# Four quads to a filter piece in place of two, in the second attention of a fused transformer kernel

### What does this kernel compute?

```python
Q, K = x_text @ Wq, x_vision @ Wk               # 4 heads of 32
scores = ...                                     # (b, h, 64, 64)
topv, topi = jax.lax.top_k(scores, 32)           # keep 32 of 64, softmax over those
attn_mean = attn.mean(axis=1)
c_t = attn_mean @ (x_vision @ Wv)
x = layernorm(x_text) * g + b
scale_in, shift_in = split(c_t @ W_film_in + b_film_in)
x = x * (1 + gate * scale_in) + gate * shift_in
y = s4d(x)        # per channel, a causal convolution along the 64 tokens
scale_out, shift_out = split(c_t @ W_film_out + b_film_out)
y = y * (1 + gate * scale_out) + gate * shift_out
xt = x_text + y
xt = xt + gelu(layernorm(xt) @ W1 + b1) @ W2 + b2
out = layernorm(xt)
```

### Which lines change?

A filter piece takes the tiles of four quads (16 columns to a matmul) in place of two (8 columns), so there are 8 pieces in place of 16. All parts behind the filter run four steps later, and the pipeline has four steps more. The rings `hq`, `ut` and `xc` grow from 6, 4, 4 to 8, 6, 8 quads. The buffer `total` (the sum ahead of the last norm) has one copy in place of two, and `second(q)` waits for `weigh(q-1)` in place of `weigh(q-2)`.

```diff
@@ -1240,9 +1240,9 @@
 
 
 HALVES = 2 * QUADS
-CHUNK = 2
+CHUNK = 4
 FRONT = (("h", 0), ("q", 0), ("q", 1)), (("q", 2), ("q", 3), ("c", 0))
-FIRST_STEP, LAST_STEP = -3, HALVES + 13
+FIRST_STEP, LAST_STEP = -3, HALVES + 17
 
 
 def half_there(x):
@@ -1259,7 +1259,7 @@
     return q if (x - start) % 2 == 0 and quad_there(q) else None
 
 
-FILM_OUT, FILTERED, TURNED, BACK, SECOND, LAST = 7, 8, 9, 10, 11, 12
+FILM_OUT, FILTERED, TURNED, BACK, SECOND, LAST = 11, 12, 13, 14, 15, 16
 
 
 def filter_piece(x):
@@ -1311,7 +1311,7 @@
     scale = float(1 / np.sqrt(DH1).astype(np.float32))
     GROUPS = 8
     GONE = -2.0 ** 127
-    HQ, UT, XC, CT, RE = 6, 4, 4, 3, 3
+    HQ, UT, XC, CT, RE = 8, 6, 8, 3, 3
     RB, DB = 3, 3
     rnum, dnum = evicted_by_scalar(), read_by_vector()
     with ExitStack() as stack:
@@ -1360,7 +1360,7 @@
         nq = m.sb("nq", (P, 2, QT, D))
         nt = m.sb("nt", (P, QN))
         hid = m.sb("hid", (P, 4, QN))
-        total = m.sb("total", (P, 2, QT, D))
+        total = m.sb("total", (P, QT, D))
         stats1, stats2 = (m.sb(n, (P, 2, QT, 6)) for n in ("stats1", "stats2"))
         mv1, mv2 = (m.sb(n, (P, 2, QT, 2)) for n in ("mv1", "mv2"))
         nbf, nbl = (m.sb(n, (P, 2, QT, 1)) for n in ("nbf", "nbl"))
@@ -1710,8 +1710,8 @@
             def last_norm(q):
                 u = q % 2
                 act.wait_ge(last_rstd, q + 1)
-                t = total[:, u, :, :]
-                apply(t, [total[:, u, k, :] for k in range(QT)], mv2[:, u, :, 1:2], nbl[:, u, :, :]).then_inc(last_ready, 1)
+                t = total[:, :, :]
+                apply(t, [total[:, k, :] for k in range(QT)], mv2[:, u, :, 1:2], nbl[:, u, :, :]).then_inc(last_ready, 1)
 
             def body(x):
                 piece = filter_piece(x)
@@ -1811,7 +1811,7 @@
 
             def weigh(q):
                 pool.wait_ge(last_ready, q + 1)
-                n = total[:, q % 2, :, :]
+                n = total[:, :, :]
                 st.then(pool.tensor_tensor(n, n, g.wide[:, 3:4, :].to_broadcast([P, QT, D]), ALU.mult))
                 st.then(pool.tensor_tensor(n, n, g.wide[:, 4:5, :].to_broadcast([P, QT, D]), ALU.add))
                 xs = g.xq(q).rearrange("p (t d) -> p t d", d=D)
@@ -1936,14 +1936,14 @@
                 n = dnum("back", q)
                 dve.wait_ge(d_ready, n + 1)
                 dve.wait_ge(resid_ready, q + 1)
-                wait(dve, x_ready, q - 1)
-                dve.tensor_tensor(total[:, q % 2, :, :], dring[n % DB][:, :].rearrange("p (t d) -> p t d", d=D),
+                wait(dve, x_ready, q)
+                dve.tensor_tensor(total[:, :, :], dring[n % DB][:, :].rearrange("p (t d) -> p t d", d=D),
                                   xq[:, q % 2, :, :], ALU.add).then_inc(d_used, 1)
 
             def last_stats_of(q):
                 dve.wait_ge(d_used, dnum("back", q) + 1)
                 for t in range(QT):
-                    last = dve.bn_stats(stats2[:, q % 2, t, :], total[:, q % 2, t, :])
+                    last = dve.bn_stats(stats2[:, q % 2, t, :], total[:, t, :])
                 st.done(last)
                 at["last", q] = st.n
 
```

### Where does the old version spend its time?

How to read it: one execution, slowest core, us unless ns; L and a number is a source line. 1 busy time by engine, 2 the same in 40 slices (tenths; PEclk the granted TensorE clock), 3 DMA queues, 4 the chain that set the end, 5 groups by cost and what they waited for, 6 DMA issues and landing times. The chain is left out here.

```text
span 1484.2 us, 33968 instructions
## 1 busy us (share of the span) xinstructions
PE 1193.3 (80%) x12415; PEld 829.7 (56%) x12415; DVE 1039.1 (70%) x4876; ACT 804.2 (54%) x1499; POOL 468.4 (32%) x672
## 2 busy tenths in 40 slices
PE   1878999999996396659586788988888888888855
PEld 0456666666664342213473466766666666676633
DVE  1488666666668687979665986969696969684226
ACT  1455555556553157959444444666666666655441
POOL 0122233232322100000005533446464646453260
PEclk9999999999998599879896656879788878777876
DMA  7000000000000530000000720200010101000000
GB/s 196 26 15 25 15 25 16 15 27 14 27 15 1 69 45 0 0 0 0 1 11 6 93 39 2 56 2 20 2 27 2 27 2 33 3 10 8 16 27 6
DMA packets 66867, 34.22 MB, mean 23 GB/s; under 512 B 38635, under 2 KB 62645, under 8 KB 66709
## 3 DMA queue, kind: packets, MB, share of 16 engines
q1 hardware_dynamic: 66708, 32.14, 10.5%
HBM read 23.55 MB, written 8.59 MB: 22 GB/s over the span
## 5 line engine op out<-in xcount | busy, mean ns | idle before, releaser
L2016 DVE MATCH_REPLACE8 sa_rest<-sa_m,sa_rest 128x64 f32<-128x64 f32 x768 | 150.4, 209 | 0.0
L834 DVE TENSOR_TENSOR at_sd<-at_s,at_mk 128x512 f32<-128x512 f32 x64 | 44.2, 690 | 122.2 <-PE at_s L684 121.9
L783 POOL TENSOR_TENSOR at_pr<-at_sd,at_sm 128x512 f32<-128x512 f32 x64 | 67.1, 1049 | 181.8 <-DVE at_sm L845 181.8
L2014 DVE MAX8 sa_m<-sa_rest 128x8 f32<-128x64 f32 x768 | 106.0, 210 | 0.4
L1787 POOL TENSOR_TENSOR sa_rest<-sa_so,sa_rest 128x512 f32<-128x512 f32 x32 | 40.6, 1269 | 189.4 <-ACT sa_rest L1651 100.6
L1544 PE MATMUL sa_ring<-sa_xc,mix_tb 64*64 64x8 f32 x4096 | 89.5, 224 | 9.5 <-issue 9.5
L752 ACT COPY at_pts<-at_pt 128x512 f32<-128x512 f32 x64 | 37.5, 586 | 105.9 <-PE at_pt L692 105.8
L1544 PEld LDWEIGHTS sa_ring<-sa_xc,mix_tb 64*64 64x64 f32 x4096 | 87.1, 175 | 13.8 <-issue 12.1
L1566 PE MATMUL sa_d<-g_w,sa_hid 128*128 128x128 f32 x512 | 73.7, 312 | 18.6 <-DVE sa_xq L1913 16.1
L684 PEld LDWEIGHTS at_s<-at_kt,at_qt 64*64 64x64 f32 x2048 | 65.5, 136 | 37.8 <-ACT at_vq L666 11.7
L1566 PEld LDWEIGHTS sa_d<-g_w,sa_hid 128*128 128x128 f32 x512 | 71.5, 226 | 26.5 <-issue 21.3
(11 more groups left out here) (305 smaller groups left out, 3181.3 us busy)
## 6 DMA issues: line engine op xcount, KB each, us to landing
at_mk<-mask_rows SPq DMA_DIRECT2D x16, 256.0 KB, 3.8
skewed_taps<-g_taps_sb SPq DMA_DIRECT2D x1, 4096.0 KB, 32.4
mix_tb<-skewed_taps SPq DMA_DIRECT2D x16, 256.0 KB, 6.9
out<-g_x SPq DMA_DIRECT2D x16, 256.0 KB, 2.6
at_ctxn<-in_ctx SPq DMA_DIRECT2D x16, 192.0 KB, 2.7
sa_ctxn<-in_ctx SPq DMA_DIRECT2D x16, 192.0 KB
g_x<-in_x SPq DMA_DIRECT2D x2, 512.0 KB, 6.1
mix_wgu<-in_L_ffn_gate_up_proj SPq DMA_DIRECT2D x1, 1024.0 KB
```

Source lines behind the costliest of these rows:

```text
L783: pool.tensor_tensor(pr[:, t % 2, :, :], sd[:, n % DEEP, :, :], sm[:, n % DEEP, :].unsqueeze(2).to_broadcast([P, 8, SEQ]), ALU.mult).then_ ...
L2014: last = dve.max(m8[:, par, k, k8, :], src[:, k, :])
L2016: last = dve.match_replace(r[:, k, :], m8[:, par, k, k8, :], src[:, k, :], GONE)
```

### How fast was the old version?

| what | value |
|---|---|
| time, median of 3 (lowest, highest) | 1481.48 us (1481.24, 1484.86) |
| profiled execution, its own time | 1486.08 us |
| its span | 1484.2 us |
| busy PE / PE weight loads | 1193.3 us (80%) / 829.7 us (56%) |
| busy DVE / ACT / POOL | 1039.1 (70%) / 804.2 (54%) / 468.4 us (32%) |
| mean granted TensorE clock | 0.851 |
| DVE L2016 MATCH_REPLACE8, 768 of them | 150.4 us |
| DVE L2014 MAX8, 768 of them | 106.0 us |
| DVE L1905 second modulation, scale, 32 of them | 12.0 us, idle before 80.4 us, mostly for ACT sa_xc L1684 |
| first and last matmul of the filter (L1544) | at 886.2 and 1404.2 us |

### Faster or slower?

Change in run time: -0.76%.

The changed kernel takes 1470.43 us (median of 13 runs, 1460.95 to 1478.24); the kernel before took 1483.88 us in the runs beside it (13 runs, 1474.72 to 1487.34). The ratio is 0.9924 with a 95% interval of 0.99 to 0.9948: faster by 0.8%, about 11 us. The forecast was 1464 us.

The account below looks back on a forecast made before the run. TensorE was taken to bound stretches with filter pieces, VectorE those without. Terms -50 + 14 + 13 + 10 gave -13 us; with the first judged rather larger, the forecast was 1464 us, 1438 to 1486 eight times in ten.

Parts of the forecast that it names:

- Eight pieces fewer: Filter on TensorE: each piece holds it 6.2 us, paid mostly by matmul and weight-load count; eight fewer remove about 50 us.
- growth of the eight that stay: Remaining filter pieces: 0.8 us more each for matmuls and 0.9 us for the three larger copies, +14 us.
- Two more quads in the drain: After the last selection: two more quads at 12.6 us each, half of 25 us returning from crowded steps, +13 us.
- The single sum: second(q) waits for weigh(q-1): about 1.3 us stall in each of nine quads under selection, some in drain, +10 us.
- The idle VectorE says the first term is rather larger: Filter stretches: VectorE's idle time means eight fewer pieces save rather more than 50 us, hence 1464 us.
- The way to the other side: Single total chains VectorE, GpSimd, ScalarE: 4 us stall for each of 16 quads, near 1492 us; slower given 0.17.

### Why was the forecast right?

The forecast was a gain, 1464 us in place of 1481, within 1438 to 1486; the kernel takes 1470.43 us, 0.76% less than before (0.5 to 1.0%). **The main cause is the one forecast: a filter piece is paid by its count of matmuls and weight loads, so half as many pieces halve the filter's time on TensorE (89.5 to 44.75 us busy). With the wider pieces alone, everything else as in the changed kernel, the time falls by 26 us (1496.93 to 1470.43), and by 22 us (1482.52 to 1459.91) where the sum ahead of the last norm, `total`, keeps its two copies. The single copy takes 10 us of that back, and the later steps cost nothing measurable.** The size came out partly by luck: two terms of the sum were wrong by some 10 us each, in opposite directions. Below, the drain is the time after GpSimd's last product with the selected weights. Term by term:

- *Eight pieces fewer, -50 us, and growth of the eight that stay, +14 us: -36 us in all.* The mechanism was right and the size too large: 22 to 26 us were gained, some 3 us for each piece taken away and not 6.2 less the growth. The matmuls did not grow at all (25.4 ns to a record at the lower clock for 8 and for 16 columns), the copies by 1.3 us to a piece where 0.9 was forecast. Up to the last selection the gain was near the forecast (33.8 us less with one copy of the sum, 39.1 with two). What the term lacked is the end: a chunk of four quads has to wait for its filter as a whole, and the last one does so when nothing is left to select. That gave back 6.5 to 11.5 us. That the gain is TensorE's time and not VectorE's waits for the filter is borne out by the later steps alone: they took these waits away (80.0 us) and the time stayed.
- *Two more quads in the drain, +25 us, of which half comes back: +13 us.* This term was mis-sized: nothing measurable is left of it. With the later steps and the longer rings alone, at the old width of a piece, the kernel takes 1.0007 of the time before (0.9982 to 1.0032): the drain grew by 17.0 us, where 25 were forecast, and the time up to the last selection fell by 20.5 us. A quad costs 11.35 us in that drain rather than 12.6, and a wait of 21.6 us for the filter, which the drain had before, is gone from it. Whether two quads' late parts simply take as long under the selection as in the drain, or the slack toward the filter paid for them, these runs do not tell apart.
- *The single sum, +10 us.* It costs 12 us alone (1.0081 of the kernel before, 1.0051 to 1.011), 10 us within the changed kernel and 14 us beside the later steps. The working behind the +10 was loose: 5.7 less 4.5 us is 1.2 and not 1.3 us, and nine such stalls make 11 us already, before any stall in the drain. The mechanism is in the trace: on GpSimd the last operations on quad q-1 (`weigh`) come behind the reciprocal standard deviations of the same step, and VectorE may write the single copy only after them. VectorE stands eight times under the selection, 18.0 us in all, 2.2 us each rather than 1.3, because `norm_in` also stands ahead on GpSimd (6.8 us from the means to the end of `weigh` in place of 5.7). The drain, where some stall was forecast, pays 1.5 to 1.8 us with the change's other parts all absent or all present, and 6.8 us with the later steps but narrow pieces: mostly VectorE waits as long there for TensorE if it need not wait for GpSimd.
- *"The idle VectorE says the first term is rather larger", which moved the forecast from -13 to -17 us.* This step failed. Idle time of VectorE in filter stretches was no measure: with the later steps alone its whole 80 us of waiting for filtered tokens went, the time stayed the same, and the waiting stood before instructions that need GpSimd's product (58.5 to 108.0 us) and TensorE's feed-forward (24.7 to 44.3 us). Without this step the sum would have given about 1468 us.
- *The way to the other side, a stall of 4 us for each of 16 quads and 1492 us.* VectorE's waits for `weigh` come to 50.3 us in 13 stalls, 3.9 us each, but that mean mixes 2.2 us under the selection with 6.5 us in the drain, and the long ones in the drain cost little. The two kernels that pay for the single sum without wider pieces are the ones that got slower, at 1497 us.

The three parts, put in one after the other, are +12 for the single sum, +3 for the later steps (1.0099 - 1.0081, within the noise) and -26 for the wider pieces; that they make -11 us is no test, since each is the difference to the step before. In another order, the later steps first and the single sum last, they read +1, -22 and +10.

What is left open: up to the last selection the wider pieces gain 39 us with two copies of the sum and 34 us with one. The execution profiled with two copies was 9 us faster than that kernel's median, so the difference may be no more than scatter. Of the smaller things that go with eight pieces fewer, ScalarE's copies (28.4 to 24.5 us busy) were not taken apart from TensorE's time.

### What carries over to other kernels?

A piece of small matmuls is worth widening as long as a matmul takes no longer with more columns, as here from 8 to 16 (more were not tried); count the pieces taken away, then add what a wider batch holds back at the end of the pipeline. A buffer given up to make room is a term of its own: here the second copy of the sum is worth 10 us, and with room for it taken from a ring that was one quad longer than needed (`ut`, 5 quads in place of 6, with no new wait in the trace) the same wider pieces make the kernel 1.4% faster than before (1459.91 us) rather than 0.8%. A wait total is not a price: take the wait away, or shift its consumer, before counting it.

### What did the runs show of the hardware?

A stream of matmuls with 64x64 float32 weights, changed at every one and placed in turn in the four 64x64 quarters of the array, runs at one record in 25.4 ns at a granted clock of 0.50 (236 in 6.00 us) and 15.0 to 15.2 ns at 1.00, the same for 8 and 16 columns; the pace does not quite double with the clock. The Trainium skill, page "TensorE: Matmul & The Clock Gate", section "Back-to-back issue gap", gives one cost for all free sizes from 1 to 64; the two sizes here agree. Its issue floor of about 25 ns, given for an isolated matmul at the higher clock, does not hold for these records, which follow one another in 15 ns there; it would hold for a float32 matmul of the program, which is two records here (256 to a piece of 128), so 30 ns. Which of the two the floor is meant to count, no run here shows.

A strided copy of ScalarE from PSUM to SBUF took 591 ns for 256 elements to a partition and 1,024 ns for 512, that is 1.7 ns for each further element; its copy of 128x512 elements in plain order (`sa_so`, L1632) took 585 ns in the same kernel. So batching the copies gained less than batching the matmuls.
